# The low weights' matmuls of the first mixture of experts take 128 contraction rows instead of 64

## The diff under test

Both matmuls with low weights, in the router and in layer one, contract over all 128 rows: the low weights now also meet the low parts of the tokens. The second halves of `w1l` and `wrl` were already filled.

```diff
@@ -951,7 +951,7 @@
                     for t in range(TILES):
                         out = side[:, t * EXPERTS:(t + 1) * EXPERTS]
                         nc.tensor.matmul(out, xs[par][:, t * P:(t + 1) * P], wrh[:, :], start=True, stop=False)
-                        last = nc.tensor.matmul(out, xs[par][0:D, t * P:(t + 1) * P], wrl[0:D, :], start=False, stop=True)
+                        last = nc.tensor.matmul(out, xs[par][:, t * P:(t + 1) * P], wrl[:, :], start=False, stop=True)
@@ -960,7 +960,7 @@
                 for j in range(2):
                     cols = slice(j * HALF, (j + 1) * HALF)
                     nc.tensor.matmul(hps[ht % 2][:, cols], w1h[:, ht, :], xs[par][:, cols], start=True, stop=False)
-                    last = nc.tensor.matmul(hps[ht % 2][:, cols], w1l[0:D, ht, :], xs[par][0:D, cols],
+                    last = nc.tensor.matmul(hps[ht % 2][:, cols], w1l[:, ht, :], xs[par][:, cols],
                                             start=False, stop=True)
```

## The computation

```python
def _L0_ffn_ref(x, Wr, br, ln_g, ln_b, W1, b1, W2, b2):
    ...
    logits = xt @ Wr + br
    probs = jax.nn.softmax(logits, axis=-1)
    top_p, top_idx = jax.lax.top_k(probs, TOP_K)
    weights = top_p / top_p.sum(axis=-1, keepdims=True)
    ...
    xe = xn[None, :, :] * ln_g[:, None, :] + ln_b[:, None, :]
    h = jax.nn.gelu(jnp.einsum('end,edh->enh', xe, W1) + b1[:, None, :], approximate=False)
    y = jnp.einsum('enh,ehd->end', h, W2) + b2[:, None, :]
    ...
    out = (weights[:, :, None] * sel).sum(axis=1)
```

## Where the time went without the edit

| what | value |
|---|---|
| time, median of three (lowest to highest) | 3276.28 us (3274.23 to 3278.04) |
| span of the profiled execution | 3282.4 us |
| PE / DVE / ACT / POOL busy over the span | 91% / 65% / 61% / 33% |
| layer one, high weights (L962): 512 matmuls | 204.8 us, 400 ns each |
| layer one, low weights (L963): 512 matmuls | 202.7 us, 396 ns each |
| layer two (L984): 1024 matmul records | 276.9 us, 620 ns each |
| ACT GELU (L1036): 256 | 285.2 us, 1114 ns each |
| ACT copy of routing weights (L1041), in 1856 to 2460 us: 112 | 65.9 us, 588 ns each |
| mean granted clock over the span | 0.949 |

### Its profile

How to read it: one execution, slowest core, us unless ns; L and a number is a source line. 1 busy time by engine, 2 the same in 40 slices (tenths; PEclk the granted TensorE clock), 3 DMA queues, 4 the chain that set the end, 5 groups by cost and what they waited for, 6 DMA issues and landing times. The chain is left out here.

```text
span 3282.4 us, 49153 instructions
## 1 busy us (share of the span) xinstructions
PE 2989.1 (91%) x18838; PEld 1128.4 (34%) x18838; DVE 2140.1 (65%) x3042; ACT 2013.9 (61%) x2973; POOL 1099.1 (33%) x1030
## 2 busy tenths in 40 slices
PE   6876999999999999999995899999997999999475
PEld 3432333333333333333332233333332554545221
DVE  3444888888888889888887333434342455555667
ACT  2224888888888888888885355555554333343153
POOL 5533223332233222333222233333332222222266
PEclk9986999999999999999997899999998999999788
DMA  7541111111111111111110000000000000000011
GB/s 193 173 124 34 31 34 38 38 34 30 32 38 38 29 29 38 38 38 29 29 39 1 1 0 0 0 0 0 0 0 1 1 0 0 0 0 0 0 52 52
DMA packets 59959, 99.67 MB, mean 30 GB/s; under 512 B 22849, under 2 KB 24002, under 8 KB 59906
## 3 DMA queue, kind: packets, MB, share of 16 engines
q1 hardware_dynamic: 48130, 56.99, 6.9%
q0 software_dynamic: 11776, 41.97, 4.4%
HBM read 44.37 MB, written 4.19 MB: 15 GB/s over the span
## 5 line engine op out<-in xcount | busy, mean ns | idle before, releaser
L716 DVE TENSOR_REDUCE nmax<-ring 128x1 f32<-128x1024 f32 x1024 | 1189.1, 1210 | 121.9 <-PE ring L653 120.8
L766 ACT ACTIVATE exps<-ring,nmax 128x1024 f32<-128x1024 f32 x1024 | 1140.2, 1114 | 201.0 <-DVE nmax L716 199.6
L667 PE MATMUL outT<-exps,vz 128*32 128x256 f32 x8192 | 640.7, 391 | 1.6 <-POOL vz L797 1.1
L653 PE MATMUL ring<-k_stack,q_stack 96*128 96x512 f16 x2048 | 618.6, 387 | 20.3 <-DMA k_stack<-split_lo 12.8
L1036 ACT ACTIVATE hid<-hps,b 128x1024 f32<-128x1024 f32 x256 | 285.2, 1114 | 315.4 <-PE hps L963 315.3
L797 POOL TENSOR_TENSOR vz<-v,rz 128x128 f32<-128x128 f32 x257 | 102.5, 399 | 1037.7 <-DVE rz L723 952.8
L667 PEld LDWEIGHTS outT<-exps,vz 128*32 128x32 f32 x8192 | 168.5, 108 | 419.7 <-issue 338.0
L1429 DVE TENSOR_SCALAR a<-sps 128x1024 f32<-128x1024 f32 x128 | 156.1, 1220 | 211.6 <-PE sps L1330 210.0
L1463 ACT ACTIVATE a<-a 128x1024 f32<-128x1024 f32 x128 | 135.3, 1057 | 252.5 <-DVE a L1429 252.5
L984 PE MATMUL yps<-hid,w 128*64 128x512 f32 x1024 | 276.9, 620 | 1.5
L653 PEld LDWEIGHTS ring<-k_stack,q_stack 96*128 96x128 f16 x2048 | 120.5, 98 | 456.9 <-ACT exps L766 314.4
(11 more groups left out here) (238 smaller groups left out, 3645.2 us busy)
## 6 DMA issues: line engine op xcount, KB each, us to landing
q_stack<-split_hi SPq DMA_DIRECT2D x256, 64.0 KB, 2.0
k_stack<-split_hi SPq DMA_DIRECT2D x256, 64.0 KB, 2.0
q_stack<-split_lo SPq DMA_DIRECT2D x128, 64.0 KB, 2.0
k_stack<-split_lo SPq DMA_DIRECT2D x128, 64.0 KB, 2.0
out_h<-h SPq DMA_DIRECT2D x16, 256.0 KB
win<-in_table,idx POOLq DMA_INDIRECT x128, 3.9
w1f<-in_m_w SPq DMA_DIRECT2D x2, 512.0 KB
w<-in_m_w SPq DMA_DIRECT2D x1, 512.0 KB
```

The source lines that it names most:

```text
L653: last = nc.tensor.matmul(tile[:, j * HALF:(j + 1) * HALF], q_st[e.group][:, e.head, e.tile * P:(e.tile + 1) * P], k_st[e.group][:, e.head ...
L667: last = nc.tensor.matmul(outT[h * DH:(h + 1) * DH, quarter], vz[:, e.n % EG, h * DH:(h + 1) * DH], e_sb[:, e.n % EG, h, quarter], start=f ...
L716: nc.vector.tensor_reduce(nmax[:, e.head:e.head + 1], ring[e.slot][:, :], axis=AX.X, op=ALU.max, negate=True).then_inc(max_done.sem, 1)
L766: nc.scalar.activation(e_sb[:, k, e.head, :], tile[:, :], ACT.Exp, bias=nmax[:, e.head:e.head + 1], scale=1.0, accum_out=zsum[:, k, e.head ...
```

## On the chip

The edit saved 3.7% of the run time.

The kernel takes 3154.41 us (3151.12 to 3158.7), against 3276.79 us for the kernel before: ratio 0.9628, 95% interval 0.9614 to 0.9642, 122.4 us less. That is faster than the forecast of 3185 us and outside its range of 3165 to 3215 us.

A forecast was written before the change was run, and what follows sets the result against it. The prediction took TensorE to bound the first mixture of experts. Layer one's 81 us and the router's 10 made about 91 us, so 3276.3 - 91 = 3185 us, range 3165 to 3215 us.

The forecast's parts named there:

- TensorE as the bound: First mixture of experts: TensorE busy 99.12 of 100 us, against 36 for DVE and 51 for ACT.
- the mechanism: Layer one: about 0.105 us per step is a weight load waiting for the matmul before it, put down to changing tile height.
- the largest term: Layer one: three steps per hidden tile hide their loads, 3 x 0.105 x 256 hidden tiles = 81 us.
- the steps into layer two: Steps into and out of layer two stay as they are, since the tile goes to 64 columns there.
- waits on other engines: After the router, where DVE is busy for some us, other engines' waits may take a few us back.
- the rest of the sum: Beyond layer one's 81 us: 10 us taken for the router, with a few us possibly lost to other engines' waits.
- the router's term: Router's 256 small matmuls, 0.11 us apart: if half a step goes, up to 14 us more, of which 10 taken.
- a lower clock as the way to a slower kernel: First mixture: denser work brings the granted clock from 0.97 to about 0.78, about 3305 us; slower by over 0.2%: 0.03.

## Afterwards

### Why the prediction missed its range, and what was right in it

**The main cause of the gain.** TensorE bounded the first mixture of experts, and each time its tile height changed (128 rows for a high-weight matmul, 64 for a low one, and back), the next weight load was no longer hidden behind the matmul ahead of it, and the next start came about 0.105 us later. With all at 128 rows, the starts of layer one's matmuls went from 0.32 to 0.215 us apart, which is 81 of the 122 us. Three runs tie this to the change of height; the kernel before took 3280.1 us beside them. With both matmuls of layer one at 64 rows (and the router at 128) the starts were also 0.215 us apart and the kernel took 3170.2 us; with the matmuls of before in the order high, high, low, low, one change inside a hidden tile instead of three, it took 3221.4 us, 59 us less; with layer one alone at 128 rows it took 3174.0 us. The page "TensorEngine Tiling (Array Packing)" of the Trainium skill says, under Key Properties, that changing the tiling mode drains TensorE. These traces agree that a change costs, 0.105 us each at the full clock. The page "TensorE: Matmul & The Clock Gate" of the Trainium skill says, under LDWEIGHTS, that a load's time goes by its columns and not by its rows. The trace agrees: the load itself took 93 ns at 64 rows and 95 at 128, so what was gained is not a shorter load.

**What the prediction had right.** TensorE as the bound; the mechanism, a load that is not hidden where the tile height changes; and the largest term, three steps in each of 256 hidden tiles, 81 us. It was also right that the steps into layer two, where the tile goes from 128 to 64 columns, keep their length: they are 0.31 us before and after. It also allowed for waits on other engines that would take some us back; almost nothing came of that. TensorE is idle before layer two for 2.5 us in all, against 1.5 us in the kernel before.

**The step that failed: the rest of the sum,** 10 us in the prediction and about 43 in the traces, in three parts: the router's term was too small, and two terms were put at nothing.

- The router was mis-sized. The prediction took half off the step of 0.11 us between its small matmuls, 15 steps in each of 16 batches, which would give up to 14 us, and took 10. With the tile height constant, an 8-column matmul with a weight load of its own takes only 0.025 us, so 15 steps x 0.085 us x 16 batches = 20 us. The page "TensorE: Matmul & The Clock Gate" of the Trainium skill gives, under Back-to-back issue gap, a floor of about 25 ns for matmuls of 1 to 64 columns, which is what the trace has. With the router alone at 128 rows, its 15 steps took 0.39 us instead of 1.65, and the kernel 3243.9 us, 36 less.
- The steps into side jobs were left out. Layer one ends on a low-weight matmul, and transposes or router matmuls of 128 rows follow it five times in each batch. That step went from 0.31 to 0.21 us: 5 x 16 x 0.105 = 8 us.
- The clock was looked at from the wrong side only. The prediction named a lower clock as the way to a slower kernel. In fact the kernel before spent about 36 us of this stage at the lower level, where two starts lie 0.54 instead of 0.32 us apart, and lost about 15 us by it; after the change the stage ran at a granted clock of 1.00 from 1824 us on. The loss differs between executions: seven others of the kernel before took 3270.6 to 3284.4 us at mean granted clocks of 0.955 down to 0.951, and the profiled one, at 0.949, is at the slow end, so a typical one probably loses less.

Together 81 + 20 + 8 + 15 = 124 us, against 123.8 us by which the stage got shorter in the profiled executions. Each term is a rounded reading and the 15 an estimate, so the agreement to 0.2 us is partly luck.

**What stays open.** Why the clock came back. The traces show where it fell: all five falls of the kernel before, and all six of the order high, high, low, low, came 0.1 to 1.4 us after the last of the router's 16 small matmuls, which in both kernels start 0.11 us apart, and none came anywhere else in this stage. In the three kernels whose router matmuls start 0.025 us apart the clock never fell there. But the slow router is not enough for a fall: it passed without one in ten of the fifteen batches whose router the kernel before reached at the full clock, and with layer one alone at 128 rows it stayed slow and the clock did not fall in the stage at all. Less idle time in the array is not enough as an explanation: with the router alone at 128 rows, a change of 1.3 us in a batch, the stage was at 1.00 as well, while the order high, high, low, low, which idles less, left it at 0.98. Nor is it the number of rows in use, since with both matmuls of layer one at 64 rows the stage ran at 1.00 from 1843 us on. The low stretches are measured, their cause isn't. They also show in the parts: layer one alone saved 106 us and the router alone 36, which is 20 more than the 122 of both; 3 of these are the slower kernel before beside the parts, and the rest fits that either part brings the clock's share and it can be had once.

It is also open what fills the 0.105 us. The load begins only with its own matmul, but the pause is not simply the load's own length: the step from a 64-row matmul into a float32 transpose was 0.31 us too, though the record of such a load is 0.14 us and not 0.095. The runs tie the pause to the change of shape and don't tell a load in the open from an array that empties first.

### What to carry to other kernels

In a stream of matmuls, look at the distance between starts and at when each weight load begins, not at the busy share: two neighbours of different tile height or width pay about 0.1 us here before the next one starts, so give neighbours one shape, padding the smaller one with rows that are there anyway, or order them so that equal shapes stand together. Count every change of shape, also those at the seams to other jobs, and for tiny matmuls nearly the whole step can go (here 0.11 to 0.025 us). If the granted clock of the stage is under 1.00 before a change, write down what a return to 1.00 would bring as a term of its own.

### What the runs showed that was not expected

Sixteen 8-column matmuls, each with a load of 128 columns (two in a row load the same slice of the tokens), start 0.025 us apart although each load's record is 0.10 us long: the records overlap one another, so a load's duration is no bound for the step. And the stretches at the lower clock in this stage, 36 us in the kernel before, vanished when only the router's steps got shorter, by 1.3 us in a batch of about 43 us; where the clock fell, it did so within 1.4 us of the router's last small matmul.
